# Criss-cross attention on eight cores: the row stage's work divided anew, and its exponentials kept in SBUF

### Which function is being tuned?

```python
# x: (8, 96, 96, 512) float32, one image per core
q, k = x @ Wq + bq, x @ Wk + bk          # 64 channels each
v = x @ Wv + bv                          # 512 channels
sv = einsum('bhwc,bgwc->bhwg', q, k)     # column scores; g == h masked with -1e30
sh = einsum('bhwc,bhuc->bhwu', q, k)     # row scores
a = softmax(concatenate([sv, sh], -1), -1)
av, ah = a[..., :96], a[..., 96:]
yv = einsum('bhwg,bgwc->bhwc', av, v)
yh = einsum('bhwu,bhuc->bhwc', ah, v)
return (yv + yh) * gamma + x
```

### What was edited?

The high and low parts are cut by columns of the flattened block (1,536 columns) and no longer by quarters: ScalarE makes 896 columns of the high part and VectorE 640; VectorE makes 1,024 of the low part and GpSimd 512 (before: 768 each). Whole shares begin with the third block (FIRST = 2). VectorE's order in a turn is high part, low part, maxima, q_rows; q_rows is made from the projection's PSUM bank with the bias added, no longer from `kq`. All 24 blocks of exponentials have SBUF buffers; they are made one turn later and stored behind all loads of `xt` and w_v. The zero rows that pad the column stage's tiles are written by GpSimd before its first subtraction. The columns of x have eight buffers instead of six.

```diff
-    XC = 2 * S
+    XC = 8
-    XA, HL, QR, ER, PC = 6, 4, 4, 6, 3
+    XA, HL, QR, PC = 6, 4, 4, 3
-    FIRST = XA
+    FIRST = 2
-    e_rows = [a.tensor(f"e_rows{i}", [W, R, L]) for i in range(ER)]
+    e_rows = [a.tensor(f"e_rows{i}", [W, R, L]) for i in range(GR)]
...
-    HI_ACT, HI_DVE, LO_DVE, LO_POOL = (0, 2), (2, KC), (0, 2), (2, KC)
+    HI_CUT, LO_CUT = 896, 1024
+    HI_ACT, HI_DVE, LO_DVE, LO_POOL = slice(0, HI_CUT), slice(HI_CUT, KC * TOK), slice(0, LO_CUT), slice(LO_CUT, KC * TOK)
...
     def pieces(g, share):
-        return [slice(k, k + 1) for k in range(KC)] if g < FIRST else [slice(*share)]
+        return [slice(k * TOK, (k + 1) * TOK) for k in range(KC)] if g < FIRST else [share]
...
-        pipeline(GR, [(XA, load_xa), (0, load_first_xc), (-4, keep_exps)])
+        for g in range(GR):
+            load_xa(g)
+        for k in range(KC):
+            load_w_v(k)
+        for g in range(GR):
             if g >= GR - 2:
                 for s in range(S):
                     load_xc(g - (GR - 2), s)
+            keep_exps(g)
...
-        pipeline(GR, [(0, within(split_low, FIRST, GR)), (0, within(make_constants, 0, 1)), (0, make_pads)])
+        make_constants()
+        pool.wait_ge(consts_made, 1)
+        for i in range(2):
+            nc.gpsimd.memset(q_cols[i][D:P, :, :], 0.0).then_inc(padded, 1)
+            nc.gpsimd.memset(k_cols[i][D:P, :, :], 0.0).then_inc(padded, 1)
+        pool.wait_ge(padded, 4)
+        for i in range(2):
+            nc.gpsimd.memset(pt_cols[i][L:P, :], 0.0).then_inc(padded, 1)
+        for i in range(XC):
+            nc.gpsimd.memset(xc[i][H:P, :], 0.0).then_inc(padded, 1)
+        pool.wait_ge(padded, PADS)
+        for g in range(FIRST, GR):
+            split_low(g)
...
         def project_kq(g):
             if g >= len(A_KQ):
                 pe.wait_ge(kq_kept, g - len(A_KQ) + 1)
+                pe.wait_ge(q_rows_made, g - len(A_KQ) + 1)
...
         def exp_rows(g):
             act.wait_ge(row_max_made, g + 1)
-            if g >= ER:
-                act.wait_ge(row_exps_kept[g % ER], (g // ER) * 16)
...
-        pipeline(GR, [(0, within(keep_kq, 0, 1)), (2, split_high), (0, within(keep_kq, GR - 3, GR)), (-3, within(exp_rows, 0, LATE)),
+        pipeline(GR, [(0, within(keep_kq, 0, 1)), (2, split_high), (0, within(keep_kq, GR - 3, GR)), (-4, within(exp_rows, 0, LATE - 2)),
+                      (-3, within(exp_rows, LATE - 2, LATE)),
                       (0, within(keep_kq, 1, GR - 3)), (-2, within(exp_rows, LATE, GR))])
...
         def move_q_rows(g):
+            if g == 0:
+                dve.wait_ge(bias_kq_loaded, 16)
             dve.wait_ge(kq_kept, g + 1)
             if g >= QR:
                 dve.wait_ge(row_scores_made, g - QR + 1)
-            nc.vector.tensor_copy(q_rows[g % QR][:, :], kq[D:P, g * TOK:(g + 1) * TOK]).then_inc(q_rows_made, 1)
-
-        pipeline(GR, [(2, within(split_high, FIRST, GR)), (-3, within(max_rows, 0, LATE)), (-1, move_q_rows),
-                      (-2, within(max_rows, LATE, GR)), (2, split_low), (0, scale_bias)])
+            nc.vector.tensor_scalar(q_rows[g % QR][:, :], bank[A_KQ[g % len(A_KQ)]][D:P, 0:TOK], bias_kq[D:P, :], None,
+                                    ALU.add).then_inc(q_rows_made, 1)
+
+        pipeline(GR, [(2, within(split_high, FIRST, GR)), (2, split_low), (-3, within(max_rows, 0, LATE)), (-1, move_q_rows),
+                      (-2, within(max_rows, LATE, GR)), (0, scale_bias)])
```

More of the change, by code:

```diff
@@ L78, in criss_cross_attention @@
     FIRST_W_V = GC - KC
-    assert GR % ER == 0 and FIRST <= XA
+    assert FIRST <= XA
     e_scratch = nc.dram_tensor("row_exps", (GR, W, R * L), FP32, kind="Internal").ap()
@@ L110, in criss_cross_attention @@
     low = Place(nc, LOW_BASE, SBUF_BASE)
+    xc_low = [low.tensor(f"xc{i}", [P, C]) for i in range(2 * S, XC)]
     w_v_raw = low.tensor("w_v_raw", [P, KC, C])
@@ L117, in criss_cross_attention @@
     q_cols = [b.tensor(f"q_cols{i}", [P, S, H]) for i in range(2)]
-    xc += [b.tensor(f"xc{i}", [P, C]) for i in range(S, XC)]
+    xc += [b.tensor(f"xc{i}", [P, C]) for i in range(S, 2 * S)] + xc_low
     pt_cols = [b.tensor(f"pt_cols{i}", [P, S * H]) for i in range(2)]
@@ L185, in criss_cross_attention @@
     row_exps_made = sem("row_exps_made")
-    row_exps_kept = sems("row_exps_kept", ER)
+    row_exps_kept = sem("row_exps_kept")
     nmax_turned = sem("nmax_turned")
@@ L226, in criss_cross_attention, with flat @@
     stored = sems("stored", 2)
-    HI_ACT, HI_DVE, LO_DVE, LO_POOL = (0, 2), (2, KC), (0, 2), (2, KC)
+    HI_CUT, LO_CUT = 896, 1024
+    HI_ACT, HI_DVE, LO_DVE, LO_POOL = slice(0, HI_CUT), slice(HI_CUT, KC * TOK), slice(0, LO_CUT), slice(LO_CUT, KC * TOK)
+    def flat(tile):
+        return tile[:, :, :].rearrange("c k t -> c (k t)")
     def pieces(g, share):
-        return [slice(k, k + 1) for k in range(KC)] if g < FIRST else [slice(*share)]
+        return [slice(k * TOK, (k + 1) * TOK) for k in range(KC)] if g < FIRST else [share]
     def split_count(g, k, from_first):
@@ L247, in wait_hi @@
     def wait_hi(eng, g, k):
-        if g < FIRST or k < HI_ACT[1]:
+        if g < FIRST or k * TOK < HI_CUT:
             eng.wait_ge(hi_act_made, split_count(g, k, True))
-        else:
+        if g >= FIRST and (k + 1) * TOK > HI_CUT:
             eng.wait_ge(hi_dve_made, split_count(g, k, False))
     def wait_lo(eng, g, k):
-        if g < FIRST or k < LO_DVE[1]:
+        if g < FIRST or k * TOK < LO_CUT:
             eng.wait_ge(lo_dve_made, split_count(g, k, True))
-        else:
+        if g >= FIRST and (k + 1) * TOK > LO_CUT:
             eng.wait_ge(lo_pool_made, split_count(g, k, False))
@@ L291, in load_xa @@
             if g >= XA:
-                wait_lo(sp, g - XA, LO_DVE[1] - 1)
-                wait_lo(sp, g - XA, LO_POOL[1] - 1)
+                for k in range(KC):
+                    wait_lo(sp, g - XA, k)
             if 0 < g < FIRST:
@@ L302, in load_xa, with wait_col_mixed @@
                 sp.dma_start(bias_out[:, :], b_v).then_inc(bias_out_loaded, 16)
+        def wait_col_mixed(n):
+            sp.wait_ge(col_mixed[n % S], n // S + 1)
         def load_xc(i, s):
             n = i * S + s
-            if i >= 2:
-                sp.wait_ge(col_mixed[s], i - 1)
+            if n >= XC:
+                wait_col_mixed(n - XC)
             sp.dma_start(xc[n % XC][0:H, :], x[:, n, :]).then_inc(xc_loaded[n % XC], 16)
@@ L311, in keep_exps, with load_w_v @@
             sp.wait_ge(row_exps_made, g + 1)
-            sp.dma_start(e_scratch[g], e_rows[g % ER][:, :, :].rearrange("w r l -> w (r l)")).then_inc(
-                row_exps_kept[g % ER], 16)
-        def load_first_xc(g):
+            sp.dma_start(e_scratch[g], e_rows[g][:, :, :].rearrange("w r l -> w (r l)")).then_inc(row_exps_kept, 16)
+        def load_w_v(k):
+            sp.dma_start(w_v_raw[:, k, :], w_v_in[:, k, :]).then_inc(w_v_loaded[k], 16)
+        for g in range(GR):
+            load_xa(g)
+        for k in range(KC):
+            load_w_v(k)
+        for g in range(GR):
             if g >= GR - 2:
@@ L318, in load_first_xc @@
                     load_xc(g - (GR - 2), s)
-        pipeline(GR, [(XA, load_xa), (0, load_first_xc), (-4, keep_exps)])
-        def load_w_v(k):
-            sp.dma_start(w_v_raw[:, k, :], w_v_in[:, k, :]).then_inc(w_v_loaded[k], 16)
+            keep_exps(g)
         def load_row(g, r):
@@ L329, in load_row @@
             elif g == 1 and r < S:
-                sp.wait_ge(col_mixed[r], GC - 1)
+                wait_col_mixed(W - XC + (r - W) % XC)
             sp.dma_start(xr[n % XR][:, :], x[n]).then_inc(xr_loaded[n % XR], 16)
@@ L334, in load_exps @@
             if g == 0:
-                for i in range(ER):
-                    sp.wait_ge(row_exps_kept[i], GR // ER * 16)
+                sp.wait_ge(row_exps_kept, GR * 16)
             if g >= 2:
@@ L348, in _ @@
                 load_xc(i, s)
-            if i - 2 < KC:
-                load_w_v(i - 2)
             if i == EARLY:
@@ L392, in split_low, with make_constants @@
         def split_low(g):
-            wait_hi(pool, g, LO_POOL[1] - 1)
+            wait_hi(pool, g, KC - 1)
             if g >= HL:
                 pool.wait_ge(kq_made, g - HL + 1)
[L396 to L400, removed]
+            nc.gpsimd.tensor_tensor(flat(xa_lo[g % HL])[:, LO_POOL], flat(xa[g % XA])[:, LO_POOL],
+                                    flat(xa_hi[g % HL])[:, LO_POOL].bitcast(FP32), ALU.subtract).then_inc(lo_pool_made, 1)
+        def make_constants():
             nc.gpsimd.memset(ident[:, :], 0.0)
@@ L615, in split_high @@
                 act.wait_ge(kq_made, g - HL + 1)
-            for ks in pieces(g, HI_ACT):
-                wait_xa(act, g, ks.stop - 1)
-                nc.scalar.copy(xa_hi[g % HL][:, ks, :], xa[g % XA][:, ks, :]).then_inc(hi_act_made, 1)
+            for at in pieces(g, HI_ACT):
+                wait_xa(act, g, at.start // TOK)
```

(22 more changed lines are left out.)

### What does the profiler show before the change?

The page is one execution under the profiler, slowest core; times in us unless marked ns, Lnnn a source line. Parts: engine busy times, 40 slices in busy tenths (PEclk is TensorE's granted clock), DMA queues, the critical chain, the costliest instruction groups (busy, mean ns, idle before and its releaser), DMA issues.

```text
span 517.0 us, 11458 instructions; the slowest of 8 cores (513.5 to 517.0 us)
## 1 busy us (share of the span) xinstructions
PE 496.9 (96%) x3575; PEld 479.5 (93%) x3575; DVE 321.7 (62%) x533; ACT 209.8 (41%) x617; POOL 105.0 (20%) x127
## 2 busy tenths in 40 slices
PE   7988888989999999999999999999999999999997
PEld 4877777779999999899999999999999999999997
DVE  3899999677777876465544555555544455555452
ACT  5876667778788888721111111111111111111110
POOL 1065655554334430120000000000000000000000
PEclk8989999899999999999999999999999999999999
DMA  8989982538766668877666666776677767676433
GB/s 214 322 306 331 266 221 60 138 85 211 186 172 172 179 171 209 240 209 242 196 195 196 194 195 203 216 213 208 202 212 209 202 204 215 199 217 205 152 123 122
DMA packets 41481, 103.51 MB, mean 200 GB/s; under 512 B 5840, under 2 KB 14032, under 8 KB 41424
## 3 DMA queue, kind: packets, MB, share of 16 engines
q1 hardware_dynamic: 41424, 102.79, 68.5%
HBM read 80.35 MB, written 22.41 MB: 199 GB/s over the span
## 4 chain that ended last, share of the span: by engine, by line
PE 77%; DVE 9%; issue 5%; DMA 4%; SPq 3%; ACT 1%; DVEq 0%; POOL 0%; ACTq 0%; POOLq 0%
PE bank L578 16%; PE bank L525 14%; PE bank L597 13%; PE bank L598 13%; PE bank L602 13%; DVE q_rows L745 5%; PE bank L449 3%; PE bank L495 3%; SPq L297 2%; DMA xa<-xt 2%; DVE nmax_row L733 2%; DMA xc<-x 1%; DMA e_in<-row_exps 1%; DVE xa_lo L721 1%; PE bank L477 1%
## 5 line engine op out<-in xcount | busy, mean ns | idle before, releaser
L597 PE MATMUL bank<-mix_hi,w_v_hi 128*128 128x384 f32 x384 | 131.5, 342 | 0.0
L889 DVE SCALAR_TENSOR_TENSOR xo<-bank,bias_out,xo 128x384 f32<-128x384 f32 x96 | 59.2, 616 | 113.5 <-PE bank L602 112.4
L598 PE MATMUL bank<-mix_hi,w_v_lo 128*128 128x384 f32 x384 | 129.2, 336 | 0.0
L687 ACT COPY pt_rows<-bank 96x384 f32<-96x384 f32 x24 | 11.4, 475 | 220.6 <-PE bank L449 220.6
L525 PE MATMUL bank<-pt_cols,xc 128*128 128x96 f32 x768 | 91.9, 276 | 1.3 <-DMA xc<-x 0.6
L525 PEld LDWEIGHTS bank<-pt_cols,xc 128*128 128x128 f32 x768 | 88.6, 192 | 2.2 <-issue 2.1
L578 PEld LDWEIGHTS bank<-pt_rows,xr 96*128 96x128 f32 x768 | 88.9, 192 | 0.0
L578 PE MATMUL bank<-pt_rows,xr 96*128 96x96 f32 x768 | 88.9, 274 | 0.0
L602 PE MATMUL bank<-mix_lo,w_v_hi 128*128 128x384 f32 x384 | 82.3, 335 | 0.0
L439 POOL TENSOR_TENSOR e_in<-e_in,factor_t 96x384 f32<-96x384 f32 x24 | 21.3, 886 | 263.0 <-DMA e_in<-row_exps 243.7
L598 PEld LDWEIGHTS bank<-mix_hi,w_v_lo 128*128 128x128 f32 x384 | 72.2, 188 | 0.0
(11 more groups left out here) (64 smaller groups left out, 569.2 us busy)
## 6 DMA issues: line engine op xcount, KB each, us to landing
xc<-x SPq DMA_DIRECT2D x96, 192.0 KB, 3.5
xr<-x SPq DMA_DIRECT2D x96, 192.0 KB, 5.0
xo<-xt SPq DMA_DIRECT2D x24, 768.0 KB, 6.4
out<-xo SPq DMA_DIRECT2D x23, 768.0 KB, 4.0
xa<-xt SPq DMA_DIRECT2D x18, 768.0 KB, 9.3
xa<-xt SPq DMA_DIRECT2D x24, 192.0 KB, 6.7
row_exps<-e_rows SPq DMA_DIRECT2D x24, 144.0 KB, 4.9
e_in<-row_exps SPq DMA_DIRECT2D x24, 144.0 KB, 4.2
```

The costliest lines, as they stand in the source:

```text
L597: nc.tensor.matmul(y, w_v[0][:, k, cols], mix_hi[g % 2][:, k, :], start=k == 0, stop=False)
L598: nc.tensor.matmul(y, w_v[1][:, k, cols], mix_hi[g % 2][:, k, :], start=False, stop=False)
L889: nc.vector.scalar_tensor_tensor(xo[g % 2][:, m, :], bank[C_Y[n % len(C_Y)]][:, 0:TOK], bias_out[:, m:m + 1], xo[g % 2][:, m, :], ALU.add, ...
```

### How fast was the old version?

| | |
|---|---|
| time, median of 3 (lowest to highest) | 519.86 us (518.4 to 522.01) |
| profiled execution: its time, span of its slowest core | 518.5 us, 517.0 us |
| spans of the 8 cores | 513.5 to 517.0 us |
| busy share of PE, DVE, ACT, POOL | 96%, 62%, 41%, 20% |
| end of the row scores on PE | 97.55 us |
| start of the steady column mix on PE | 112.94 us |

### Faster or slower?

New time over old: 0.9853, so faster.

| | before | after |
|---|---|---|
| time, median | 519.13 us (517.7 to 522.01, 4 runs) | 511.91 us (511.54 to 512.11, 4 runs) |
| span of the slowest core, and of the others | 517.0 us, 513.5 to 516.5 | 509.6 us, 506.7 to 509.2 |

The ratio is 0.9853, 95% interval 0.9808 to 0.9898: faster by 1.5%, or 7.2 us between the medians. The prediction was 509 us, 504 to 514.5. Times are medians of all executions; the ratios leave out a few slow ones, in which some cores ran at a lower clock. In the two later series, those of the experiments, the kernel before took 517.62 and 517.89 us, and the kernel after was not run again: against these the gain is 5.7 to 6.0 us. Each experiment's ratio is to the kernel before in its own series.

The account below looks back on a forecast made before the run. VectorE was taken to pace the row stage at 3.72 us a turn, then TensorE at about 3.1; some 18 blocks gaining 0.6 us each make 11 us, all on the path: 509 us, range 504 to 514.5.

Parts of the forecast that it names:

- VectorE set the pace, and its copy of q_rows was waiting and not work: Row stage past six blocks: VectorE sets the 3.72 us turn; its 1.77 us copy waits out GpSimd's 1.84 us subtraction.
- The cure: VectorE's row-stage turn: q_rows from PSUM (about 0.55 us), placed last, GpSimd cut from 768 to 512 columns; turn 2.9 us.
- The pace of about 3.1 us, set by TensorE: Row stage: TensorE needs 3.16 us at most and becomes the limit, DMA 3.05 us; pace falls to about 3.1 us.
- The strongest rival: Row stage: GpSimd holds VectorE's 1,024-column subtraction; turn 4.1 us, kernel 527 us; slower by over 1% given 0.05.
- Some 18 blocks gain 0.6 us each, the first six keep their time: Row stage: some 18 blocks gain 0.6 us each, 11 us; the first six, paced by arriving data, keep their time.
- All of it is on the path: End of row stage: the whole 11 us shortens the kernel, since column scores wait for the last block.
- The column mix gains nothing from eight buffers and an earlier w_v: Column mix: TensorE already runs without gaps there, so eight buffers or an earlier w_v gain nothing.

Follow-up runs that it names:

- six blocks in parts: Kernel after, with the first six blocks instead of two loaded and split in four parts each: 509.16 us, ratio 0.9821.
- The exponentials' part alone: Kernel before, with all 24 blocks of exponentials resident, made a turn later and stored behind all loads of xt: 517.79 us, ratio 0.9997.
- the division alone: Kernel before, with new cuts (896/640, 1,024/512), VectorE's new order and q_rows from PSUM; exponentials, stores and first six blocks unchanged: 548.5 us, ratio 1.0572.

### Why was the prediction right, and what it sized wrongly?

The main cause of the gain: in the row stage a turn of one block fell from 3.72 to 3.13 us, because VectorE no longer spends it waiting for GpSimd's SBUF operations. TensorE, idle 0.56 us per turn before, now has no idle time and sets the pace. From block 10 to block 22 that is 44.8 against 37.6 us, 7.2 us for 12 turns. Behind them 1.4 us are lost again and 0.9 won, which leaves 6.7 us on the median core. The kernel's time fell from 519.13 to 511.91 us.

- *VectorE set the pace, and its copy of q_rows was waiting and not work*: right. The copy took 1.77 us beside GpSimd's subtraction and 0.35 us where GpSimd was idle, as this line of one core's timeline of the kernel before shows:

```profile
14.54 0.35 DVE L745 COPY q_rows<-kq 64x384 f32<-64x384 f32 x1
```

- *The cure*: the forecast named three things, q_rows from PSUM, its place last in VectorE's turn, and a smaller share for GpSimd, and did not price them apart. With the copy from SBUF put back alone the kernel took 514.36 us; VectorE's turn was 3.22 us, and blocks 10 to 22 took 38.95 us. So in the steady turns most of the gain lies in the shares and the order, which were not tried apart; in the kernel's time about half of it does (ratio 0.9921, against 0.9853 for the whole change). The mutually excluding operations of a turn sum to 0.56 + 1.84 + 0.35 + 0.96 = 3.7 us before, and after to 0.49 for the high part and 2.36 for the two subtractions, 2.85 us, less than TensorE's 3.13; with the copy of 0.35 put back they sum to 3.2. The Trainium skill ("SBUF — State Buffer", "Who interferes with whom") says that whoever issues first holds the pair of ports and the other blocks fully; the trace agrees, with 1.23 us for VectorE's subtraction when it starts first and 2.06 when it comes second, of which 1.08 lie behind GpSimd's end.
- *The pace of about 3.1 us, set by TensorE*: right, 3.13 measured.
- *The strongest rival, that VectorE's subtraction is held as the copy was*: the mechanism is there (2.06 us), the price is not. VectorE starts 0.1 us before GpSimd in all but one to three of a core's 22 whole blocks, so GpSimd is the one held (2.25 us), and in the steady stretch TensorE does not wait for GpSimd's end. Where VectorE came second there, TensorE lost nothing.
- *Some 18 blocks gain 0.6 us each, the first six keep their time*: this is the step that failed, and it holds the missing 4 us. The gain per block was right, the count was not. Block 3 starts 4.5 us later than before (21.0 against 16.55), block 6 2.45 us later, and block 10 at the same time (43.45 and 43.4); only 12 turns from there to block 22 are net gain. From block 3 on TensorE is practically never idle; the loss lies ahead of it. Blocks now come whole from the third on, and on every core TensorE waits 2.2 to 3.3 us for the high and the low part of block 2, as on the slowest (timeline):

```profile
15.02 0.41 PE L472 MATMUL bank<-xa_hi,w_kq_hi 128*128 128x384 f32 x1 [1.77 <-ACT xa_hi L627]
...
17.09 0.66 PE L477 MATMUL bank<-xa_lo,w_kq_hi 128*128 128x384 f32 x1 [1.50 <-DVE xa_lo L728]
```

  On four cores 0.4 to 1.6 us for q_rows of block 0 come on top. In the first 27 us TensorE's clock is also at 1.2 GHz for 3.4 us or more on every core, 10.2 us on the slowest; before, for 3.4 us at a time, it was so in the row stage's first 33 us on three cores. With six blocks in parts the kernel took 509.16 us: the waits for block 2 were gone, but q_rows of block 0, which VectorE's new order puts behind the low part of block 3, held TensorE for 2.3 to 3.0 us. Taking q_rows ahead for three blocks as well moved that wait to the first whole block (2.6 to 4.0 us) and won nothing (510.69 us). What the start costs without any such wait stays open.
- *All of it is on the path*: 1.4 us came back between block 22 and the column mix, and the traces show two reasons. Twice there TensorE waits for q_rows, before for 0.5 us each, after for up to 1.2 and for 0.9 us. And on five of the eight cores its clock is at 1.2 GHz for 3.4 us just behind these waits (one of them, windows, the granted clock third from the right):

```profile
90.00:95.00 5.00, 4.87 (x28) 3.62 (x27) 2.63 (x10) 2.91 (x18) 3.48 (x6) 0.66 0.83 249
```

  These five take 18.0 to 19.6 us for the stretch, the other three, which waited as well, 17.2 to 17.6; before, the one core with such a fall took 18.7 and the other seven 17.2 to 17.3. Why q_rows comes later there was not tried; by the lists of steps ScalarE makes the exponentials of two blocks in one turn, once before and twice after.
- *The column mix gains nothing from eight buffers and an earlier w_v*: 0.9 us for the median core. The four kernels with these two take 109.8 to 110.6 us for it, the four without 111.3 to 112.0; which of the two does it was not tried. In the kernel with the new division and the later exponentials and without those two, TensorE lost 2.7 us in the column mix to loads of columns on one core, which the forecast did not see as a danger.
- *What the forecast did not price at all*: the parts don't add. The exponentials' part alone gave 517.79 us (no difference), the division alone 548.5 us (ratio 1.0572), since maxima behind the low part and exponentials in the same turn make a ring of 4.9 us through ScalarE and VectorE. With the exponentials a turn later the ring is gone, yet the kernel took 526.65 us, with zero rows still written during the stage and, on the slowest core, some 14 us of TensorE at 1.2 GHz. The forecast named the later exponentials only as stores moved behind the loads; their place in ScalarE's list is what lets the new order run.

### What carries over to other kernels?

An operation that takes several times its usual length while another engine works, as the copy did here (1.77 against 0.35 us), may be waiting inside its own bar: compare it with the same operation where the other engine is idle, and add up all the operations of a turn that exclude one another before deciding which to move. When the order on one engine is changed, follow each wait round the other engines within a turn; an order that frees one resource can close a ring that only a step one turn later opens. Count the gain from the block at which the steady pace begins, by the start times of blocks, and not from the block at which the old pace began.

### What did the runs show of the hardware?

- GpSimd's subtraction of 512 columns takes 1.28 us alone and 2.25 beside VectorE's; in the profile's groups it looked slower (2.03 us on average) than the 768 columns before (1.84), though it does less.
- GpSimd's writing of zero rows held VectorE's one-input cast but not its two-input subtraction: beside zero rows being written the high part of 640 columns took 0.86 us instead of 0.49 (beside GpSimd's subtraction 0.82), while the low part of 768 columns beside them took its usual 0.96, as in the kernel before:

```profile
53.73 0.56 POOL L419 MEMSET xc<- 32x512 f32 x1
53.85 0.96 DVE L721 TENSOR_TENSOR xa_lo<-xa,xa_hi 128x768 fp32r<-128x768 f32 x1
```

  The Trainium skill ("SBUF — State Buffer", "Who interferes with whom") says the second in so many words, that two SBUF inputs contend with GpSimd instructions that read SBUF, not with ones that only write it; the trace agrees.
- TensorE's clock fell at its waits at the start: on the slowest core after the change, behind a wait of 1.77 us and in one of 1.50, to 1.2 GHz from 16.3 to 26.5 us; on each of the others for 3.4 to 6.8 us. Products of 384 columns followed one another in 0.32 us there and in 0.17 at 2.4 GHz.
